# A feature-major copy of the feed-forward rows, scaled on ScalarE and turned on TensorE in the last stage

## The edit

The feed-forward stage stores each node tile a second time, feature-major as it stands in `YT` before it is turned (`y_cols`). In the last stage, the node pass loads `y_cols` instead of `y_rows`. ScalarE applies the batch norm's scale and shift in place, with one column each per partition; TensorE turns the result into two PSUM banks that the node pass did not use; one VectorE operation adds x from SBUF to it. This replaces three VectorE operations (times scale, plus x, plus shift). The load of a tile is issued a step earlier. The edge pass and the gathers are unchanged; `y_rows` is still stored for the gathers.

```diff
@@ feed-forward, sync
                         else:
+                            eng.dma_start(y_cols[i - ET], YT[:, t.slot(4)]).then_inc(cols_stored[t.slot(4)], 16)
                             eng.dma_start(tiles(y_rows)[i - ET], Y[:, t.slot(4)]
...
+                    eng.wait_ge(cols_stored[(ET + s) % RING], 16 * len(range(s, NT, RING)))
@@ feed-forward, vector, before YT is written
                         if n >= RING:
                             eng.wait_ge(yy_ready, n - RING + 1)
+                            eng.wait_ge(cols_stored[s], 16 * (n // RING))
@@ last stage
+            pY = ps[2:4]
@@ last stage, scalar
+                def load(t, lag):
+                    await_free(eng, n_.xf_ready, t, lag)
+                    for dst, src in ((n_.Y, y_cols), (n_.X, tiles(a["x"]))):
+                        eng.dma_start(dst[:, t.slot(lag)].rearrange("p j d -> p (j d)"),
+                                      src[t.unit(lag)]).then_inc(n_.loaded[t.slot(lag)], 16)
+
                 def nodes(t):
-                    if t.has(0, NT):
-                        await_free(eng, n_.v2_ready, t, 0)
-                        for dst, src in ((n_.X, a["x"]), (n_.Y, y_rows)):
...
+                    if t.first(0):
+                        load(t, 0)
...
+                    if t.has(1, NT):
+                        y = n_.Y[:, t.slot(1)].rearrange("p j d -> p (j d)")
+                        await_slot(eng, n_.loaded, t, 1, 32)
+                        eng.activation(y, y, ACT.Identity, bias=col2[:, 1:2], scale=col2[:, 0:1]).then_inc(y_scaled, 1)
                     if t.has(3, NT):
                         deviation(eng, t, n_)
                     if t.has(2, NT):
                         square(eng, t, n_)
+                    if t.has(-1, NT):
+                        load(t, -1)
@@ last stage, vector
                 def nodes(t):
-                    if t.has(2, NT):
-                        await_slot(eng, n_.loaded, t, 2, 32)
...
-                        eng.tensor_tensor(n_.v1[:, :, :], n_.Y[:, t.slot(2)],
-                                          sc2b[:, :].unsqueeze(1).to_broadcast([P, ROWS, D]),
-                                          ALU.mult).then_inc(n_.v1_ready, 1)
...
                     if t.has(2, NT):
-                        plus_x(eng, t, n_)
+                        await_slot(eng, n_.loaded, t, 2, 32)
+                        await_unit(eng, y_turned, t, 2)
+                        await_free(eng, on_ready, t, 2)
+                        eng.tensor_tensor(n_.xf[:, t.slot(2)].rearrange("p j d -> p (j d)"),
+                                          n_.X[:, t.slot(2)].rearrange("p j d -> p (j d)"),
+                                          pY[t.slot(2, 2)][:, :], ALU.add).then_inc(n_.xf_ready, 1)
...
                     if t.has(2, NT):
-                        plus_shift(eng, t, n_)
+                        row_sums(eng, t, n_)
                     if t.has(3, NT):
                         sum_squares(eng, t, n_)
-                    if t.has(2, NT):
-                        row_sums(eng, t, n_)
@@ last stage, tensor
+                    if t.has(1, NT):
+                        await_unit(eng, y_scaled, t, 1)
+                        await_free(eng, n_.xf_ready, t, 1, 2)
+                        for g in range(4):
+                            mm = eng.transpose(pY[t.slot(1, 2)][:, g * P:g * P + P],
+                                               n_.Y[:, t.slot(1), 2 * g:2 * g + 2].rearrange("p j d -> p (j d)"),
+                                               ident[:, :])
+                        mm.then_inc(y_turned, 1)
```

More of the change, by code:

```diff
@@ L126, in build @@
     y_rows = dram("y_rows", (NP, D))
+    y_cols = dram("y_cols", (NT, P, 512))
     yd_rows = dram("yd_rows", (EU, P, GROUPS * D))
@@ L988, in build @@
             y_stored = sems(c, "y_stored")
+            cols_stored = sems(c, "cols_stored")
             turned = sem(c, "turned3")
@@ L1291, in build @@
             fold2 = sb(c, "fold2", [1, 2, D])
+            fold2t = sb(c, "fold2t", [1, 2, 2, D])
+            col2 = sb(c, "col2", [P, 2])
             pT, pE, pV, pO = ps[0:2], ps[2:4], ps[4:6], ps[6:8]
             pS, pD = ps[0], ps[1]
+            pY = ps[2:4]
             chain = sem(c, "chain4")
@@ L1308, in build @@
             proj_ready = sem(c, "proj_ready")
+            col2_ready = sem(c, "col2_ready")
+            y_scaled = sem(c, "y_scaled")
+            y_turned = sem(c, "y_turned")
             on_ready = sem(c, "on_ready")
@@ L1341, in plus_x @@
                     await_unit(eng, b.xf_ready, t, 3)
[L1342 to L1349, removed]
+                eng.tensor_tensor(b.v2[:, :, :].rearrange("p (e g) d -> p e g d", e=2),
+                                  b.v1[:, :, :].rearrange("p (e g) d -> p e g d", e=2),
+                                  b.X[:, t.slot(2)].rearrange("p (g e) d -> p e g d", e=2), ALU.add
+                                  ).then_inc(b.v2_ready, 1)
             def plus_shift(eng, t, b):
                 await_unit(eng, b.v2_ready, t, 2)
-                await_free(eng, on_ready if b is n_ else x2_ready, t, 2)
+                await_free(eng, x2_ready, t, 2)
                 eng.tensor_tensor(b.xf[:, t.slot(2)], b.v2[:, :, :],
@@ L1452, in _ @@
                 eng.activation(st[:, 8], st[:, 7], ACT.Exp, scale=-0.5).then_inc(fold_rstd_ready, 1)
-                def nodes(t):
-                    if t.has(0, NT):
-                        await_free(eng, n_.v2_ready, t, 0)
-                        for dst, src in ((n_.X, a["x"]), (n_.Y, y_rows)):
-                            eng.dma_start(dst[:, t.slot()].rearrange("p j d -> p (j d)"),
-                                          tiles(src)[t.unit()]).then_inc(n_.loaded[t.slot()], 16)
+                def load(t, lag):
[3 more added lines that the diff above has]
+                                      src[t.unit(lag)]).then_inc(n_.loaded[t.slot(lag)], 16)
+                def nodes(t):
+                    if t.first(0):
+                        load(t, 0)
                     if t.has(4, NT):
@@ L1530, in _ @@
                 eng.wait_ge(w_zeroed, ZEROED)
+                eng.wait_ge(col2_ready, 1)
                 pipeline(eng, NT, DEPTH, nodes)
@@ L1551, in _ @@
                 fold_shift(link, eng, st, st[:, 8], vec2[:, 0], vec2[:, 1], off2[:, :], fold2[:, 0], fold2[:, 1])
+                for q in range(2):
+                    link(eng.tensor_copy(fold2t[:, :, q], fold2[:, :, :]))
                 eng.sem_inc(folded, 1)
                 eng.wait_ge(spread, 1)
+                eng.tensor_copy(col2[:, :], pO[1][:, 0:2]).then_inc(col2_ready, 1)
                 link(eng.tensor_copy(sc2b[:, :], pO[0][:, 0:D]))
@@ L1569, in nodes @@
                 def nodes(t):
-                    if t.has(2, NT):
-                        await_slot(eng, n_.loaded, t, 2, 32)
-                        if not t.first(2):
-                            await_unit(eng, n_.v2_ready, t, 3)
-                        eng.tensor_tensor(n_.v1[:, :, :], n_.Y[:, t.slot(2)],
-                                          sc2b[:, :].unsqueeze(1).to_broadcast([P, ROWS, D]),
-                                          ALU.mult).then_inc(n_.v1_ready, 1)
                     if t.has(6, NT):
@@ L1666, in _ @@
                 eng.matmul(pO[0][:, 0:2 * D], ones[0:1, :], fold2[:, :, :].rearrange("o k d -> o (k d)"),
-                           start=True, stop=True).then_inc(spread, 1)
+                           start=True, stop=True)
+                for k in range(2):
+                    mm = eng.matmul(pO[1][:, k:k + 1], fold2t[:, k].rearrange("o t d -> o (t d)"), ones[0:1, 0:1],
+                                    start=True, stop=True)
+                mm.then_inc(spread, 1)
                 eng.wait_ge(w_zeroed, ZEROED)
```

## The computation

```python
# layer 0, behind the attention
x = x + x2
x = _batch_norm(x, gamma1, beta1)
ff = jax.nn.relu(x @ W1 + b1) @ W2 + b2
x = x + ff
x = _batch_norm(x, gamma2, beta2)        # over all nodes: one scale and one shift per feature
...
# between the layers and layer 1
x = x_in + x
h = jnp.maximum(_layernorm(x, axis=-1), 0.0)
proj = h @ W_kernel + W_bias             # split into h, Q, K, V
edges = Q[receivers] + K[senders] + (edge_features @ We_kernel + We_bias)
nodes = h + segment_sum(sigmoid(edges) * V[senders], receivers)
x = x + nodes
```

## Baseline

| what | before |
| --- | --- |
| profiled execution: its own time | 3550.91 us |
| profiled execution: its span | 3549.1 us |
| TensorE clock granted, mean over the span | 0.898 |
| busy: PE, DVE, ACT, POOL | 2797.6, 2770.1, 1693.5, 2133.6 us |
| eight DVE operations of a node tile (L1574, L1580, L1343, L1588, L1354, L1376, L1361, L1369) | 676 to 692 ns each, 98 times |
| TensorE in a node tile: bias L1676, projection L1679, transposes L1687 | 140.9, 137.4, 69.5 us over the pass |
| ScalarE in a node tile: L1463, L1381, L1387, L1391 | 597, 630, 295, 209 ns each |
| first and last start of L1574 (node pass) | 2252.4, 2726.4 us |
| first start of L1606 (edge pass on DVE) | 2745.3 us |
| Y_nodes<-y_rows, 256 KB, issue to landing | 3.2 us (median) |

### One profiled run, no edit

One profiled execution on the slowest core, in us unless ns is written; L12 is line 12 of the kernel. 1 busy time (PEld: TensorE's weight loads), 2 busy tenths in 40 slices (PEclk: granted clock), 3 DMA queues, 4 the chain that ended last, 5 costly groups with the idle time before them and its releaser, 6 DMA issues. The chain is left out here.

```text
span 3549.1 us, 50902 instructions
## 1 busy us (share of the span) xinstructions
PE 2797.6 (79%) x13860; PEld 1436.2 (40%) x13860; DVE 2770.1 (78%) x4486; ACT 1693.5 (48%) x3638; POOL 2133.6 (60%) x1964
## 2 busy tenths in 40 slices
PE   5776899899998977993399999466676568888887
PEld 0002455454454554441144444244444234444444
DVE  8994888988889864652156656799998679999997
ACT  5664555555555521441155555233332356666665
POOL 6777777777777722777400000688888775555555
PEclk9999999999999966996699999788887779999988
DMA  7884333333333203641133333566666444444442
GB/s 224 249 246 115 86 90 91 90 87 87 93 86 91 75 24 101 184 131 49 56 108 113 107 112 103 157 199 200 200 199 191 131 128 139 140 139 137 139 139 80
DMA packets 349504, 453.94 MB, mean 128 GB/s; under 512 B 82039, under 2 KB 183142, under 8 KB 349290
## 3 DMA queue, kind: packets, MB, share of 16 engines
q10 hardware_dynamic: 166014, 258.72, 22.7%
q1 hardware_dynamic: 120556, 133.74, 11.9%
q0 software_dynamic: 62720, 58.88, 8.3%
HBM read 287.97 MB, written 168.59 MB: 129 GB/s over the span
## 5 line engine op out<-in xcount | busy, mean ns | idle before, releaser
L461 POOL DMA_INDIRECT Gr<-in_x,gidx x784 | 830.0, 1059 | 257.8 <-issue 229.8
L1414 POOL DMA_INDIRECT Gr<-y_rows,gidx x392 | 493.7, 1259 | 614.7 <-DMA gidx<-in_src_groups 495.5
L1425 POOL DMA_INDIRECT out_rows<-Oe,sidx x392 | 421.1, 1074 | 273.5 <-ACT Oe L1489 179.6
L1070 POOL DMA_INDIRECT z_rows<-late,late_idx x264 | 256.8, 973 | 213.7 <-DMA late<-o_rows 128.2
L1107 ACT ACTIVATE R<-ps,b1c 128x512 f32<-128x512 f32 x294 | 202.2, 690 | 349.3 <-PE ps L1218 333.8
L1218 PE MATMUL ps<-XT,w 64*128 64x512 f32 x1176 | 294.1, 619 | 0.0
L1207 PE MATMUL ps<-R,w 128*64 128x512 f32 x1176 | 286.5, 608 | 1.2 <-ACT R L1107 0.7
L1156 DVE TENSOR_SCALAR R<-ps,b1c 128x512 f32<-128x512 f32 x294 | 220.6, 751 | 81.9 <-PE ps L1218 76.7
L772 DVE TENSOR_TENSOR_SCAN GM<-ps,GM,X_nodes 128x512 f32<-128x512 f32 x194 | 247.6, 1276 | 0.9 <-ACT ps L669 0.3
L1698 PE MATMUL ps<-wo,HD 128*128 128x64 f32 x784 | 160.8, 288 | 78.5 <-DVE AG L1653 78.4
L575 PE MATMUL ps<-HT,wlr 128*128 128x512 f32 x392 | 206.4, 651 | 19.7 <-ACT HH L659 19.6
(11 more groups left out here) (226 smaller groups left out, 6840.9 us busy)
## 6 DMA issues: line engine op xcount, KB each, us to landing
X_nodes<-in_x ACTq DMA_DIRECT2D x196, 256.0 KB, 3.1
X_edges<-x_ends ACTq DMA_DIRECT2D x196, 256.0 KB, 3.0
z_rows<-hn ACTq DMA_DIRECT2D x98, 256.0 KB, 2.1
x_ends<-Gr SPq DMA_DIRECT2D x98, 256.0 KB, 2.3
Zt<-z_rows SPq DMA_DIRECT2D x98, 256.0 KB
y_rows<-Y SPq DMA_DIRECT2D x98, 256.0 KB
Y_nodes<-y_rows ACTq DMA_DIRECT2D x98, 256.0 KB, 3.2
out_rows<-On ACTq DMA_DIRECT2D x98, 256.0 KB, 2.1
```

Source lines behind the costliest of these rows:

```text
L461: eng.indirect_dma_start(out=Gr[:, t.slot(), 2 * g + side, :], out_offset=None, in_=a["x"], in_offset=bass.IndirectOffsetOnAxis(ap=gidx[:, ...
L1070: eng.indirect_dma_start(out=z_rows, out_offset=bass.IndirectOffsetOnAxis(ap=late_idx[:, u, g:g + 1], axis=0), in_=late[:, u, g * D:g * D ...
L1414: eng.indirect_dma_start(out=Gr[:, i % RING, g, :], out_offset=None, in_=y_rows, in_offset=bass.IndirectOffsetOnAxis(ap=gidx[:, EU - 1 - i ...
L1425: eng.indirect_dma_start(out=out, out_offset=bass.IndirectOffsetOnAxis(ap=sidx[:, i, g:g + 1], axis=0), in_=Oe[:, i % RING, g, :], in_offs ...
```

## Measured

Change in run time: -1.6%.

The changed kernel takes 3495.02 us (median of four runs, 3492.24 to 3500.46) against 3555.35 us for the kernel before (median of four): ratio 0.9836, 95% interval 0.981 to 0.9862, some 58 us faster by the ratio and 60 by the medians. The profiled execution spans 3495.4 us against 3549.1.

What follows compares the result with a forecast made beforehand. GpSimd's gathers, which the scatters follow in its queue, were taken to set the end: 38 us saved there, less 5 us for the second store, 33 us net, giving 3520 us, range 3482 to 3560.

Steps and rivals of the forecast that it cites:

- the end of the gathers sets the end: Last stage: GpSimd's queue gathers y_rows from 2233.6 to 2845.4 us and only then starts the scatters, so time follows the gathers.
- a shorter node pass has no part on the path: Last stage: the edge pass already waits for the scatters, so about 65 us off the node pass counts nothing directly.
- The node pass's own length: Node pass: TensorE's 3.3 us a tile plus four transposes gives about 4.0, with waits 4.3 us, 98 tiles in 420 us.
- The 485 us that the prediction gave the old pass: Node pass before the change: 98 tiles in 485 us, against 420 us after it, about 65 us less.
- the pace of the gathers: Node pass: fewer VectorE operations and new gaps bring each gather from 1.63 to about 1.52 us; gathers end 38 us earlier.
- a long gather ends a fixed time after VectorE changes operations: Gathers beside VectorE: the long one ends 0.37 us after VectorE's change, read as a wait for an operation's end.
- The forecast of a slower kernel: Node pass: gathers lock onto three VectorE operations each, 1.83 us, giving about 3575 us with the extra store; chance 0.15 slower.
- The 5 us allowed for the second store: Feed-forward: the second store of 256 KB a tile hides behind TensorE; 5 us allowed for it.
- 38 were forecast: Last stage: the gathers end after some 575 us instead of 613, 38 us saved.

## Review

### Why the prediction was right in its direction and low in its size

The main cause: GpSimd's 392 gathers of y rows, on whose end the scatters and so the kernel's end depend, spend 437.4 us instead of 493.7, because the change takes three of five VectorE operations with two SBUF inputs out of each node tile (times scale, plus x, plus shift), and a gather that starts while such an operation runs waits for its end. A variant of the kernel before, with the same eight VectorE operations a tile at the same pace and with the edge pass starting at the same time, but with three of the five (times scale, plus shift, centering) reading one of their inputs from PSUM, had its last gather at 2779.7 us instead of 2845.4 and took 3504.5 us for 3554.5.

- That the end of the gathers sets the end was right. It moved from 2846.4 to 2786.2 us, and the span from 3549.1 to 3495.4. With the node pass made 74 us shorter in another way, by row sums over 16 of the 64 features, and the five operations left as they were, the kernel's time fell by only 14 us, and every engine but GpSimd stood still before the scatters.
- That a shorter node pass has no part on the path was not quite right. Where the gathers were sped up alone, they were done before the edge pass had enough results for them: the scatters then took 719 us from first to last instead of 693, in the profiled execution, one of that variant's two longer ones. With the gathers sped up and the node pass shortened, the gain was 81 us, where the two alone gave 50 and 14. The change does both, so it collects the gathers' gain in full.
- The node pass's own length was right, 4.30 us a tile as taken, but by luck: the prediction took it from 4.0 us of TensorE's work and some waits, and TensorE's work was 2.9 us a tile. TensorE's clock rose from 0.85 to 1.00 of full speed in that pass, and it was busy 99.5 of 150 us (101.7 before); what fills the tile is a round of waits, VectorE for the new transposes, those for ScalarE, ScalarE for the other transposes. The 485 us that the prediction gave the old pass are 480 by its own 4.90 us a tile, so the pass would get 60 us shorter and not 65; from first to last start of a tile it got 57 us shorter. Nothing else in the forecast hung on this.
- The step that failed is the pace of the gathers: "Fewer operations and new gaps on VectorE should give about 1.52" us each in the node pass. The traces show 1.43 (150 us over 105). The prediction had seen rightly that a long gather ends a fixed time after VectorE changes operations, but took any operation for a hindrance, and counted from one change too late: 0.37 us after a change, where the gather had waited for the change before that, 0.96 us ahead of its end. What delays it is the second SBUF input alone. A row sum (one input) and an add from PSUM (one input in SBUF) let a gather pass in 1.01 us, the centering makes it 1.35. So the new operation, which reads X from SBUF and the turned rows from PSUM, costs the gathers nothing. The number of operations says little: the kernel with shorter row sums started 91 gathers in 150 us of the node pass, the kernel before 92.
- The forecast of a slower kernel, with gathers that lock onto three VectorE operations each, did not come true, but the rule alone does not exclude it. The two operations with two SBUF inputs that are left, ReLU and centering, lie three operations apart, and of the 21 gathers that started in the ReLU operation 20 were followed by one that started in the centering. What breaks the rhythm is VectorE's wait for the turned rows before the new add, 69.7 us over the pass: of the 94 gathers that started in the centering 93 were followed by one in that wait or in the add, which took 1.01 us. An estimate by the same rule, with the six operations of a tile back to back at the traces' 0.60 us from start to start, has every gather start in one of the two, 1.8 us apart. The gathers would then end about where they did before: 14 ahead of the pass, 196 in its 353 us, 43 in 60 us of edge work and 139 at 1.32 us make 615 us for 613. No run shows that case.
- The 5 us allowed for the second store of the feed-forward were not needed. In the feed-forward's 400 us from 1800 to 2200 the DMA engines' share went from 0.34 to 0.50 and TensorE stayed busy 399.88 us of 400 (399.87 before); the last stage's first gather came at 2229.7 us (2233.6 before). The 3.9 us are within what the kernels profiled here differ by: 2228.6 to 2236.3 us, with the second store or without.
- One small loss was not foreseen: the scatters take 6.5 us more, 699.8 for 693.3 us from first to last. In the edge pass between 2850 and 3450 us TensorE had a mean granted clock of 0.89 instead of 0.91 and was busy 520.4 us instead of 503.1. It does not need the change's edit: in the kernel before with the gathers sped up and the node pass shortened the scatters took 698.5 us at a clock of 0.89, and with the node pass shortened alone 689.7 us at 0.92. Whether the clock is the cause stays open.

In sum, between the two profiled executions: 56 us from the gathers where 38 were forecast, nothing shown for the store where 5 were allowed, 3.9 us of an earlier start that lies within the spread of the kernels profiled, and 6.5 us given back in the edge pass.

### What to carry to other kernels

When the queue of an indirect DMA sets the end, look at how long each of its instructions lasts, and sort them by the VectorE operation that runs when they start. Moving one of a VectorE operation's two SBUF inputs into PSUM (a broadcast row, a row sum, a matmul's output) leaves that operation as long as it was and can still make the kernel faster. And before counting on a faster queue, look at who is next in line: the gain ends where the next wait takes over, as with the edge pass here.

### What the runs showed of the hardware

- In the node pass a gather is delayed only if the operation with two SBUF inputs is running when the gather starts; one that begins later, during the gather, costs nothing. In the kernel before, a gather at 2523.45 us took 1.01 us although the centering, with two SBUF inputs, began at 2524.09, within it. A delayed gather ended 0.95 to 0.97 us after the operation in which it had started, in the node passes of all six kernels profiled here.
- The delay goes one way. VectorE's own operations with two SBUF inputs did not get longer beside the gathers: the one that multiplies by the scale took 681 to 693 ns in all of its 98 executions.
- The order of operations matters through the rhythm, not only their number. Walking the 392 gathers by this rule over the recorded VectorE operations of the kernel before, 1.31 us from one to the next where none waits, gives the end that was measured (2847 us for 2846). By this walk, freeing two operations (times scale, plus shift) of their second SBUF input alone would have moved the gathers' end by about 1 us, from 2847 to 2846, and freeing the centering too by 66 us; only the second was run on the chip, and its last gather started at 2779.7 us.
- TensorE's granted clock in the node pass (2450 to 2600 us) was 0.85 of full speed in the kernel before and 0.82 with three operations reading an input from PSUM, and 1.00 in the changed kernel and with the shorter row sums. The bias matmul of the node pass fell with it from 808 to 610 ns on average between the kernel before and the changed one.
